# Two sets of scales for two recurrent layers: one from the first 40 steps of x, one from all of x

### What does this kernel compute?

```python
def step0(h, x_t):                      # layer 0, 128 steps, 512 features, alpha and b per feature
    gate = sigmoid(h @ Wh.T + x_t @ Wz.T + b0)
    return tanh(h * (1 - alpha) + gate * x_t)
x = x + scan(step0, h_init=cond, over x)
def step1(h, xw_t):                     # layer 1
    return tanh(xw_t + h @ Wh1)         # xw = x @ Wx + b1
x = x + scan(step1, h_init=cond, over x)
```

### What does the change do?

- Scales come in two sets ("epochs"). The first is from the largest |x| of steps 0 to 39 and serves the steps up to 39; the second is from all of x and serves the later ones. The other pieces of the maximum (8 steps each) are taken in slots 7 to 17, the second set is found and spread in slots 17 to 19, and the recurrent weights are multiplied by the ratio of the two in slots 22 to 25 (layer 0) and 30 to 33 (layer 1), on VectorE, into the space of the raw input weights.
- The loads are in another order: the small inputs in one transfer, layer 0's weights, x up to step 40 in pieces of 8 steps, layer 1's weights, then the rest of x.
- Layer 1's weights are squared, rounded and cut in slots 0 to 7 and not before slot 0. Its first products with x come in slots 7 and 8.
- The bias is split in columns on VectorE and turned by TensorE (before: in rows, on GpSimd).
- TensorE's warming matmuls (128x512) are 3, 9, 4 and 5 (before: 8, 2 and 3), and 8 of them no longer wait for the last pieces of the maximum.
- In the last 8 slots, layer 1's step is made in two halves of the features, as layer 0's, in layer 0's PSUM banks.

```diff
-    X_ENDS = [*range(0, T, 16), T - 8, T]
+    PEAK = 8
+    X_ENDS = [*range(0, EPOCH, PEAK), *range(EPOCH, T, 2 * PEAK), T]
+    ALONE = T - LAG
+
+    def pieces(layer, step):
+        return HALVES if layer == 0 or step >= ALONE else (range(K),)
...
-                    if 0 <= d < N1:
+                    if 0 < d < N1:
                         g = 2 * SLOTS1.index(t % 4)
                         lots = [(1, d, g, range(K))], [(1, d, g + 1, range(K))]
+                if t == SECOND_FROM + 1:
+                    lots = [(1, 0, 0, range(K))], [(1, 0, 1, range(K))]
+                if t == LAG:
+                    lots = [(1, 0, 2, range(K)), (1, 0, 3, range(K)), *lots[0]], lots[1]
...
+            sp.dma_start(small_in[:, :], small).then_inc(small_loaded, DMA_INC)
             load_w(0, W_IN, wz)
             load_w(0, W_REC, wh0)
-            load_w(1, W_IN, wx)
             for n, (begin, end) in enumerate(zip(X_ENDS, X_ENDS[1:])):
+                if begin == EPOCH:
+                    load_w(1, W_IN, wx)
+                    load_w(1, W_REC, wh1)
                 sp.dma_start(x_in[:, begin:end], x[:, begin:end]).then_inc(x_loaded[n], DMA_INC)
-            load_w(1, W_REC, wh1)
...
-            for group in (FIRST, IN1):
-                turn_squares(group)
-                spread_early(group)
-            pe.wait_ge(x_peak_part_made, len(X_ENDS) - 4)
-            keep_warm(WARM)
-            turn_x_peak()
-            keep_warm(2)
-            spread_set(0)
-            keep_warm(3)
-            pe.wait_ge(b_step[0], 8)
+            for layer in range(2):
+                turn_bias(layer)
+            pe.wait_ge(b_made, 2)
+            turn_squares(FIRST)
+            spread_early(FIRST)
+            keep_warm(3)
+            turn_squares(REC0)
+            keep_warm(9)
+            turn_x_peak(0)
+            keep_warm(4)
+            spread_set(0, 0)
+            keep_warm(5)
...
+                    if u >= ALONE:
+                        product_by_halves(1, u)
...
-                if at == TURN1:
+                if at == TURN_IN1:
+                    turn_squares(IN1)
+                if at == TURN_IN1 + 1:
+                    spread_early(IN1)
+                if at == TURN_REC1:
                     turn_squares(REC1)
                 if at == SPREAD1:
-                    spread_set(1)
+                    spread_set(1, 0)
+                if at == EPOCH_TURN - 1:
+                    turn_x_peak(1)
+                if at == EPOCH_TURN:
+                    for layer in range(2):
+                        spread_set(layer, 1)
+                if at == EPOCH_TURN + 1:
+                    for layer in range(2):
+                        pe.wait_ge(scales_made[layer], 2)
...
-                if at == TAKE1:
-                    load_scales(1)
-                if ROUND1 <= at < ROUND1 + W_PIECES:
-                    round_w(1, W_REC, at - ROUND1, scales[1][:, C_REC:C_REC + 1], W_PIECES)
+                if SQUARES_REC1 <= at < SQUARES_REC1 + 2:
+                    for n in range(2):
+                        sum_weight_squares(REC1, 1, W_REC, 2 * (at - SQUARES_REC1) + n)
...
+                if ROUND_IN1 <= at < ROUND_IN1 + 2:
+                    for n in range(2):
+                        round_w(1, W_IN, 2 * (at - ROUND_IN1) + n, early[IN1][:, 0:1], W_PIECES)
...
+            def rescale_w(layer, n):
+
+                dve.wait_ge(ratio_step[layer], 2)
+                dve.wait_ge(w_lo_made[layer][W_IN], W_PIECES if layer else W_PARTS)
+                dve.wait_ge(w_lo_made[layer][W_REC], W_PIECES)
+                nc.vector.tensor_scalar(w_part(w_later[layer][n // 2], n % 2), w_part((w_hi, w_lo)[n // 2][layer][W_REC], n % 2),
+                                        ratio[layer][:, :], None, ALU.mult).then_inc(w_later_made[layer], 1)
...
+                for n in peaks_of(at):
+                    find_x_peak_part(n)
+                if at == EPOCH_TURN - 1:
+                    find_x_peak(1)
+                for layer in range(2):
+                    if 0 <= at - RESCALE[layer] < 4:
+                        rescale_w(layer, at - RESCALE[layer])
                 if u is not None:
                     sum_parts(1, u)
                 if t is not None and t < T - 1:
                     cut_h(0, t)
...
+                if at == EPOCH_TURN:
+                    find_x_cap(1)
+                    for layer in range(2):
+                        find_scales(layer, 1)
+                if at == EPOCH_TURN + 1:
+                    for layer in range(2):
+                        take_scales(layer, 1)
```

More of the change, by code:

```diff
@@ L37, with cond_recurrences @@
 W_PARTS, W_PIECES = 2, 4
[L40 to L46, removed]
+EPOCH, EPOCH_TURN = 40, 18
+SQUARES_REC1, TURN_IN1, TURN_REC1, SPREAD1, ROUND_IN1, ROUND_REC1 = 0, 0, 2, 4, 2, 5
+PEAKS = (0, 0, 0, 0, 0, 0, 0, 1, 1, 1, 1, 1, 1, 1, 1, 1, 1, 1)
+RESCALE = (22, 30)
+SECOND_FROM = 6
+GROUPS = FIRST, REC0, IN1, REC1 = range(4)
+GROUP_SIZE, SQUARE_PARTS = (2, 1, 1, 1), (2, 2, 2, 4)
+W_IN, W_REC = range(2)
+COND = 1
 C_X, C_REC, UNSCALE, SCALE = range(4)
-BIAS_ROWS = (0, 32, 64)
-def cond_recurrences(nc, x, cond, wz, wh0, wx, wh1, b0, alpha, b1, out):
+BIAS_PARTS = 3
+def cond_recurrences(nc, x, small, wz, wh0, wx, wh1, out):
     T, K, B = x.shape[1:]
@@ L55, in cond_recurrences @@
     HALVES = (range(K // 2), range(K // 2, K))
-    PIECES = (HALVES, (range(K),))
-    X_ENDS = [*range(0, T, 16), T - 8, T]
+    PEAK = 8
[3 more added lines that the diff above has]
+        return HALVES if layer == 0 or step >= ALONE else (range(K),)
     def nth(layer, step, piece=None):
-        pieces = len(PIECES[layer])
-        return (step + 1) * pieces if piece is None else step * pieces + piece + 1
+        earlier = 2 * step if layer == 0 else step + max(0, step - ALONE)
+        return earlier + (len(pieces(layer, step)) if piece is None else piece + 1)
     def nth_state(layer, step, piece=None):
-        return nth(layer, step + 1, piece)
+        if step < 0:
+            return len(pieces(layer, step)) if piece is None else piece + 1
+        return len(pieces(layer, -1)) + nth(layer, step, piece)
     def of(blocks):
@@ L93, in cond_recurrences @@
                               for la in range(2)] for name, dt in (("w", F32), ("w_hi", F16), ("w_lo", F16)))
+        w_later = [[w_raw[la][W_IN][:, :, :].bitcast(F16)[:, :, n * K * P:(n + 1) * K * P] for n in range(2)]
+                   for la in range(2)]
         ident = sb("ident", [P, P])
@@ L97, in cond_recurrences @@
         ones_wide = sb("ones_wide", [P, P])
-        squares = sb("squares", [P, K * K * P // W_PARTS], BF16)
+        squares = sb("squares", [P, K * K * P // 2], BF16)
         square_parts, square_sum, top, field, caps, early_exp, early_bits, early = (
             [sb(f"{name}{n}", [rows, GROUP_SIZE[n], *more], dt) for n in GROUPS]
-            for name, rows, more, dt in (("square_parts", P, (W_PARTS,), F32), ("square_sum", P, (), F32), ("top", 1, (), F32),
+            for name, rows, more, dt in (("square_parts", P, (4,), F32), ("square_sum", P, (), F32), ("top", 1, (), F32),
@@ L110, in cond_recurrences @@
         set_signs = sb("set_signs", [1, 4])
         set_offset = per_layer(sb, "set_offset", [1, 4])
[L112 to L115, removed]
+        cap_sums = per_layer(sb, "cap_sums", [1, 2])
+        sums, set_exp, set_bits, scales, scale_row = (
+            [[sb(f"{name}{la}{e}", shape, dt) for e in range(2)] for la in range(2)] for name, shape, dt in (
+                ("sums", [1, 2], F32), ("set_exp", [1, 4], I32), ("set_bits", [1, 4], I32), ("scales", [P, 4], F32),
+                ("scale_row", [P, P], BF16)))
@@ L133, in cond_recurrences @@
         table_out = sb("table_out", [P, 1])
-        acc0 = [[bank(f"acc0_{half}{par}")[:, :].rearrange("p (n g t b) -> p n g t b", n=2, g=2, b=B)
-                 for par in range(2)] for half in range(2)]
+        acc0_bank = [[bank(f"acc0_{half}{par}") for par in range(2)] for half in range(2)]
+        acc0 = [[a[:, :].rearrange("p (n g t b) -> p n g t b", n=2, g=2, b=B) for a in banks] for banks in acc0_bank]
         acc1_bank = [bank(f"acc1_{par}") for par in range(2)]
@@ L210, in nth_piece, with epoch_of, squares_before, peaks_of @@
             return n + 1 - (0 if layer else 2 * CHUNK[0] // PIECE)
+        def epoch_of(step):
+            return int(step >= EPOCH)
+        def squares_before(group):
+            return sum(GROUP_SIZE[n] * SQUARE_PARTS[n] for n in range(group))
+        def peaks_of(at):
+            first = EPOCH // PEAK + sum(PEAKS[:at])
+            return range(first, first + PEAKS[at]) if at < len(PEAKS) else ()
         block = ctx.enter_context(nc.Block())
@@ L284, in where, with w_rec @@
                 return divmod(step, CHUNK[layer]) if step else (1, 0)
+            def w_rec(layer, step, n):
+                return w_later[layer][n] if epoch_of(step) else (w_hi, w_lo)[n][layer][W_REC]
```

(93 more changed lines are left out.)

377 lines of the change are left out of this document (188 added, 189 removed).

### Where does the old version spend its time?

One profiled execution on the slowest core, in us unless ns is written; L12 is line 12 of the kernel. 1 busy time (PEld: TensorE's weight loads), 2 busy tenths in 40 slices (PEclk: granted clock), 3 DMA queues, 4 the chain that ended last, 5 costly groups with the idle time before them and its releaser, 6 DMA issues.

```text
span 373.6 us, 23120 instructions; the slowest of 8 cores (367.9 to 374.0 us)
## 1 busy us (share of the span) xinstructions
PE 323.5 (87%) x9947; PEld 310.5 (83%) x9947; DVE 255.7 (68%) x1231; ACT 248.2 (66%) x1178; POOL 134.4 (36%) x350
## 2 busy tenths in 40 slices
PE   0105657899999999999999999999999999999873
PEld 0002545799999999999999999999999999999873
DVE  0297657777777777777777777777777777666521
ACT  4652525577777777777777777777777777776621
POOL 3532027333333333333333333333333333333210
PEclk9999665699999999999999999999999999996665
DMA  7993000000000000000000000000000000000000
GB/s 155 294 329 126 1 2 3 4 5 31 6 31 8 27 10 27 9 25 14 25 12 24 15 21 18 12 23 11 28 10 29 9 29 6 33 4 31 5 32 28
DMA packets 5298, 14.10 MB, mean 38 GB/s; under 512 B 838, under 2 KB 1094, under 8 KB 5196
## 3 DMA queue, kind: packets, MB, share of 16 engines
q1 hardware_dynamic: 4896, 12.59, 10.8%
q10 hardware_dynamic: 300, 0.05, 0.1%
HBM read 8.44 MB, written 4.19 MB: 34 GB/s over the span
## 4 chain that ended last, share of the span: by engine, by line
PE 80%; DVE 9%; DMA 4%; ACT 3%; issue 2%; SPq 1%; ACTq 0%; POOLq 0%; POOL 0%; DVEq 0%
PE acc L301 27%; PE acc L291 26%; PE acc L274 16%; PE acc L276 8%; DMA x_in<-x 4%; PE acc L271 3%; DVE x_peak_parts L545 2%; ACT h L469 1%; DVE z L627 1%; PE gate L237 1%; DVE arg L640 1%; SPq L218 1%; DVE h_parts L648 1%; DVE w_lo_rec L588 1%; DVE w_lo_in L588 1%
## 5 line engine op out<-in xcount | busy, mean ns | idle before, releaser
L291 PE MATMUL acc<-h_parts,w_lo_rec 128*128 128x16 f16 x4096 | 160.2, 170 | 10.0 <-ACT h_parts L474 5.3
L301 PE MATMUL acc<-h_parts,w_hi_rec 128*128 128x32 f16 x4096 | 155.9, 178 | 0.3
L627 DVE TENSOR_REDUCE z<-acc 128x64 f32<-128x128 f32 (+1 forms) x381 | 93.3, 246 | 83.3 <-PE acc L301 62.4
L291 PEld LDWEIGHTS acc<-h_parts,w_lo_rec 128*128 128x128 f16 x4096 | 136.0, 97 | 14.4 <-ACT h_parts L474 7.3
L301 PEld LDWEIGHTS acc<-h_parts,w_hi_rec 128*128 128x128 f16 x4096 | 130.2, 97 | 0.8 <-DVE h_parts L648 0.2
L274 PE MATMUL acc<-x_parts,w_hi_in 128*128 128x128 f16 (+1 forms) x768 | 124.0, 248 | 0.0
L276 PE MATMUL acc<-x_parts,w_lo_in 128*128 128x64 f16 (+1 forms) x768 | 113.6, 210 | 0.0
L758 POOL TENSOR_TENSOR x_leaked<-h,leak 128x64 f32<-128x64 f32 x127 | 43.5, 343 | 180.6 <-DVE h_parts L648 180.5
L274 PEld LDWEIGHTS acc<-x_parts,w_hi_in 128*128 128x128 f16 x768 | 73.6, 102 | 3.0
L276 PEld LDWEIGHTS acc<-x_parts,w_lo_in 128*128 128x128 f16 x768 | 73.5, 102 | 0.0
L463 ACT ACTIVATE gate<-z 128x32 f32<-128x32 f32 x256 | 51.0, 201 | 33.5 <-DVE z L627 14.4
(11 more groups left out here) (89 smaller groups left out, 164.7 us busy)
## 6 DMA issues: line engine op xcount, KB each, us to landing
out<-outs SPq DMA_DIRECT2D x15, 256.0 KB, 2.2
x_in<-x SPq DMA_DIRECT2D x7, 512.0 KB, 15.7
w_rec<-wh SPq DMA_DIRECT2D x4, 512.0 KB, 15.2
w_in<-wz SPq DMA_DIRECT2D x2, 512.0 KB, 6.1
w_in<-wx SPq DMA_DIRECT2D x2, 512.0 KB, 12.2
x_in<-x SPq DMA_DIRECT2D x2, 256.0 KB, 19.5
out<-outs SPq DMA_DIRECT2D x1, 192.0 KB, 1.9
b_rows<-b ACTq DMA_DIRECT2D x6, 2.0 KB
```

Of the source, the lines that this page charges most:

```text
L291: mm = nc.tensor.matmul(acc[:, 0, at, :], w_lo[layer][W_REC][:, k, g * P:(g + 1) * P], h_parts[layer][:, k, 0, :], start=first and step == ...
L301: mm = nc.tensor.matmul(acc[:, :, at, :], w_hi[layer][W_REC][:, k, g * P:(g + 1) * P], h_parts[layer][:, k, :, :], start=False, stop=k == ...
L627: nc.vector.tensor_reduce(z[layer][:, of(ks), :], acc(chunk), AXIS.X, ALU.add).then_inc(z_made[layer], 1)
```

### How fast was the old version?

| what | value |
|---|---|
| median of 3 runs (range) | 373.82 us (373.66 to 373.99) |
| profiled execution, its time | 375.98 us |
| profiled execution, span of the page | 373.6 us (cores 367.9 to 374.0) |
| granted TensorE clock, cores | 0.923 to 0.952 of full |
| PE busy | 323.5 us (87%) |
| DVE busy | 255.7 us (68%) |
| ACT busy | 248.2 us (66%) |
| POOL busy | 134.4 us (36%) |
| HBM read | 8.44 MB |
| chain that ended last | PE 80%, DVE 9%, DMA 4%, ACT 3% |

### What happened to the run time?

The kernel now needs 0.53% less time.

The changed kernel takes 372.45 us (median of 20 runs, 371.39 to 375.80), the kernel before, timed beside it 20 times, 374.02 us. The ratio is 0.9947, with a 95% interval of 0.9930 to 0.9963: 0.5% faster, where 1.6% was forecast. The direction was right and the gain a third of the forecast; the time lies at the very end of the range given (362.5 to 372.5). In one of the 20 executions, that of 375.80 us, the cores of one die ran at a lower clock, and comparisons leave such executions out.

A forecast was written before the change was run, and what follows sets the result against it. The prediction took the start to be bound by the load of x and the scales that need all of it. Its terms summed to -4.5 us and, leaning a little to more, gave 368.0 us, range 362.5 to 372.5.

The forecast's parts named there:

- Start: 9.5 us earlier: At the start, with 40 steps of x loaded first, the scales stand at about 26.5 us instead of 36.1.
- The second set: 3 us of waits and 1 us of rescaling: TensorE waits in slots 18 and 19 for a dozen small VectorE operations, 3 us; rescaling the weights costs 1 us.
- The rival named in the prediction: TensorE's pauses in slots 17 to 19 bring clock 0.67 for some 20 us; kernel near 376 us; slower given 0.08.
- Slots 0 to 7: 2 us: Slots 0 to 7 take layer 1's input weights and two more TensorE waits for VectorE: 2 us longer.
- the maximum's pieces: 2 us: With both layers running, eleven pieces of about 0.57 us nearly fill VectorE, which has 15.24 of 20 us: 2 us.
- The end: 3 us: Layer 1 alone at the end, by halves, saves 0.4 us of 2.0 us a step, 3 us in all.
- the lean of 1.3 to the fast side: Beyond the sum of -4.5 us, a little more gain, since some additions will fall into slack: 368 us.

### Why was the prediction wrong?

**The cause of the outcome.** The change makes a second set of scales, and that costs 7.2 us: without it the kernel took 365.22 us instead of 372.45. It is paid in slots 7 to 23, almost all of it in 17 to 23 (22.8 us, against 16.7 without it and 16.4 in the kernel before). Slots 0 to 8 took 3.1 us longer than before; 0.5 of that went with the second set, and the rest is put down to layer 1's weights, which are now prepared there (argued from the chain of waits; no run leaves them out). The two take back nearly all that the first set, from 40 steps of x, wins at the start: 9.9 us in the mean of the cores. What is left comes from the end, 1.8 us.

**Start: 9.5 us earlier.** 9.9 us: layer 0's first gate came at 32.7 us in place of 42.6 in the mean of the cores. The closeness is in part luck. The forecast was read from core 7, where that gate came 12.1 us earlier and the scales stood at 25.1 us in place of 36.1, when 26.5 was forecast. One reading on the way was wrong: the maximum was said to end at 30.0 us with 3.6 us of warming matmuls behind it. On the slowest core it ended at 32.3 us, beside the warming, which held TensorE only 1.1 us past it.

**The second set: 3 us of waits and 1 us of rescaling.** This is the step that failed most, and it failed in size: the stretch from slot 17 to slot 24 lost 6.1 us against the kernel without a second set, where 4 were forecast. The mechanism that was named, TensorE waiting for a dozen small operations of VectorE, was there, and its price was nearly right: slot 18, which holds the pause (0.80 us of work in 3.00), was 3.3 us longer. What was put at nothing lies behind and ahead of it: slot 19 was 1.8 us longer and slot 17 was 0.3. The ratio of the two sets and the rescaling, in slots 20 to 23, cost 0.7, not 1.

The runs took it apart. With TensorE's spreading and the loads of the scales one slot later, the kernel took 370.49 us, 2.0 less. With no part for TensorE at all it took 372.20 us and this stretch 21.7 us; on cores with the same clock that is 1.4 us less than in the changed kernel. With the twelve small operations in three lots it took 371.80 us. With the same three lots ahead of layer 1's sum, and not behind the cut of layer 0's state, it took 369.12 us, and the stretch 18.9 us. So 3.9 of the 6.1 us hang on where the operations stand in the orders of the engines, and about 1.9 on VectorE's order alone (20.8 against 18.9 us on cores at full clock). The place that was chosen is a bad one: twelve operations, all but the first on one to four elements, 2.5 us from the first to the last, stand between the cut of layer 0's state and the sum of layer 0's next products, where the recurrence waits for VectorE. The twelve in one lot at the better place were not run. Two more things lie in the slot behind the pause that the prediction did not count: the low clock, below, and four register loads of ScalarE, 1.2 us, ahead of layer 1's tanh. In the kernel with the lots at the better place the slot that holds these loads and the search for the ratio was still 0.8 us longer than a free one; no run leaves the loads out.

The same trace has the counterexample: eleven pieces of the maximum, 0.66 us each, stand ahead of layer 1's sum. Their slots took 2.42 us against 2.34 in the kernel before, and with the pieces left out they still took 2.39 to 2.41. From slot 9 to slot 17 it was 0.8 us more than before, 0.3 of it with the second set, where the prediction had 2. VectorE is busy 15.24 us in 20 in the steady slots of the kernel before; what its free time is worth hangs on where in the slot it lies. How small operations add up is also in the Trainium skill ("VectorE: DVE Perf Modes", section "The TRN2 errata"): an operation pays a fixed latency whatever its size, so many small ones pay it many times. The trace agrees: an operation on one element took 0.14 to 0.15 us, and a maximum over 512 elements a partition 0.66 us.

**The clock.** The rival named in the prediction was that TensorE's pauses bring the low clock. It came, but short: after 3 us with 0.80 us of work the granted clock of core 2 was 0.53 at 93 to 96 us, and full from 100 us on. In the seven other cores half clock, the lower of the two levels, lasted 6.8 us, not the 20 us at 0.67 that the rival had. The Trainium skill ("TensorE: Matmul & The Clock Gate", section "What's actually happening") says that activity releases a throttle that is otherwise on, which the trace shows in both directions here. With the lots ahead of layer 1's sum, TensorE had no such pause and the clock stayed at 1.00. What 6.8 us of low clock cost can be read from the cores of the kernel with the spreading one slot later: 21.55 us from slot 17 to slot 24 with it, 20.61 without. So about 0.9 of the 6.1 us is clock in the changed kernel too; that is an estimate, as none of its cores was without.

**Slots 0 to 7: 2 us, and the maximum's pieces: 2 us.** 1.5 us from slot 0 to slot 8, 1.6 more in slot 8, where the first products of layer 1 with x now stand, and 0.8 from slot 9 to slot 17: 3.9 in place of 4. The sum was right by luck, its parts were not.

**The end: 3 us.** 1.8 us: with the last steps whole again, the time from the last slot of layer 0 to the last tanh was 18.5 us against 16.7, and the kernel took 373.55 us. Some 0.3 of the 1.8 is clock: with the clock alike (0.77 and 0.75 of full) the stretch took 18.1 us whole and 16.6 by halves. The direction was right and 0.4 us a step was too much: here halves of an operation were not half as long. The sum over four blocks took 0.30 us and over two 0.24, the tanh 0.27 and 0.23, and the two halves' tanh follow each other on ScalarE. A step went from 2.00 to 1.74 us.

**The core that was read.** The durations were taken from the slowest core, 374.0 us, but the profiled execution of before had cores from 367.9 to 374.0. Part of that is in the first products with x, which ran at the clock that each core happened to have: on core 2 they took 3.3 us at a granted clock of 1.00, on core 7 5.5 us at 0.50, the lower of the two levels (1.2 against 2.4 GHz). The windows of these two cores of the kernel before:

```profile
35.50:38.80 3.30, 3.02 (x36) 2.66 (x36) 3.29 (x10) 3.30 (x7) 0.00 (x0) 1.00 0.01 2
```

```profile
37.70:43.20 5.50, 5.50 (x37) 4.52 (x38) 3.39 (x10) 3.36 (x6) 0.00 (x0) 0.50 0.00 1
```

In the changed kernel no core took over 4.8 us for them, and slot 0 began between 31.6 and 33.6 us on all cores, before between 40.3 and 44.8. In these two executions the mean of the spans fell by 1.1 us and the largest by 3.9. Over 19 executions of each kernel the mean fell from 369.5 to 369.0 us and the largest from 371.9 to 370.6, so the cores do lie closer together. The measured time, that of the slowest core, fell by 1.6 us. That the narrower starts are the reason is argued from one profiled execution of each kernel, not shown by a run.

**The sum.** Forecast: -9.5 - 3 + 2 + 2 + 3 + 1 = -4.5 us, and 1.3 us more because some additions would fall into slack. Measured: -9.9 - 1.8 + 3.1 + 0.8 + 6.3 + 0.3 = -1.2 us in the mean of the cores. The second set's 2.3 us too little, the end's 1.2 too much and the lean of 1.3 to the fast side make most of the miss. Only the pieces of the maximum fell into slack, 1.2 us cheaper than forecast. Taken with its pieces of the maximum, the second set was forecast at 6 us, and leaving it out gained 7.2.

### What carries over to other kernels?

Work taken out of a start and put into a loop costs what its place in the loop makes of it: small operations between a state's cut and the next sum of the same recurrence were paid in full, the same ones in the gap where VectorE stood idle cost about a third (0.2 against 0.7 us a slot for four). Look for that gap, not only at the engine's busy share; and count small dependent operations by number (some 0.2 us each with the gap behind it), register loads of ScalarE besides, at 0.3 us each. On eight cores, read the durations from several cores before one of them carries the sum.

### What did the runs show of the hardware?

- A register load of ScalarE from SBUF took 0.28 us, and four in a row 1.2 us.
- After a stretch of 3 us with 0.80 us of work (88 to 91 us) TensorE's granted clock on core 2 was still 1.00; it was 0.53 in 93 to 96 us, when the work had begun again. On core 0 the same pause ran from 89.2 to 92.2 us, and the clock was at half from 90.6 to 97.4 us. So the same pause cost one core 3.4 us at half clock and another 6.8.
- 6.8 us at half clock made the same stretch of work 0.9 us longer (21.55 against 20.61 us).
- Half-size operations of 32 and 64 elements a partition kept 80 to 85% of the whole one's time (VectorE's sum 0.24 against 0.30 us, ScalarE's tanh 0.23 against 0.27 us).
